# Masks and logits in four 64x64 quarters of the array, and index products in float32

## The edit

Masks and logits are computed in 64x64 quarters of the array. For each pair of heads, four small products with contraction rows 0 to 63 or 64 to 127 write partitions 0 to 63 or 64 to 127 of the two heads' banks; two of the mask's quarters need the selection with its halves exchanged, so a copy of it (`hidden_x`) is made by DMA. A logit now has six of the nine part products (48 rows and 3 of bound, instead of 72 and 3; the three of the smallest parts are left out), and the operands are held twice, in the lower and the upper half of the partitions. The index operands are no longer split into parts: they are kept in float32, for the first sequence in SBUF and for the others through memory, and one float32 product a head with 64 rows takes the place of three bfloat16 passes with 128, two heads in the two row halves. One relu then covers two heads. In the last sequence TensorE masks two heads of a group (before, one) and VectorE the other two in one instruction.

```diff
-KROWS = PARTS * PARTS * DK
+HALF = P // 2
+Q_RUNS = (3, 2, 1)
+KROWS = sum(Q_RUNS) * DK
...
-UNMASKED = 1
+UNMASKED = 2
 RING = 4
-EARLY = 2 * IH
+EARLY = IH
...
-QK_DMAS = 3 + 5
-INDEX_DMAS = 6 + 4
+QK_DMAS = 2 * 2 * len(Q_RUNS)
+BOUND_DMAS = 2 * 2
+INDEX_DMAS = 2
...
-        self.iq_op = sb("iq_op", [P, 2, 3, IH, BANK], BF16)
-        self.ik_op = sb("ik_op", [P, 2, 2, S], BF16)
+        self.idx = sb("idx", [P, 3, S], F32)
...
+            cols = slice(BANK * half, BANK * (half + 1))
+            sp.dma_start(self.idx[:, 0:2, cols], t["index"][b, :, 0:2, cols]).then_inc(self.s_iqk[half], 16)
+            sp.dma_start(self.idx[:, 2, cols], t["index"][b, :, 2, cols]).then_inc(self.s_iqk[half], 16)
...
-        if c >= 2 or later(n):
-            pe.wait_ge(self.s_relu, NCHUNK * n + c - 1)
-        qc = slice(P * (i % 4), P * (i % 4) + P)
-        for m, kc in enumerate((0, 0, 1)):
-            last = self.nc.tensor.matmul(self.dots_ps[:, c % 2, 0:wd], self.iq_op[:, half, m, h, qc],
-                                         self.ik_op[:, half, kc, c0:c0 + wd], start=(m == 0), stop=(m == 2))
+        i, c0, wd, d = CHUNKS[c]
+
+        for half in range(2):
+            if c == half * HALF_CHUNKS:
+                if isinstance(n, int) and n == 0:
+                    pe.wait_ge(self.s_made, 3 * half + 3)
+                else:
+                    pe.wait_ge(self.s_iqk[half], 16 * INDEX_DMAS * n)
+
+        if c >= 1 or not isinstance(n, int):
+            pe.wait_ge(self.s_relu, NCHUNK * n + c)
+        for e in range(2):
+            rows = slice(ID * e, ID * e + ID)
+            last = self.nc.tensor.matmul(self.dots_ps[:, e, 0:wd], self.idx[rows, d, P * i:P * (i + 1)],
+                                         self.idx[rows, 2, c0:c0 + wd], start=True, stop=True)
         last.then_inc(self.s_dots, 1)
...
-        r = self.relu[:, c % 4, 0:wd]
-        self.nc.scalar.activation(r, self.dots_ps[:, c % 2, 0:wd], ACT.Relu).then_inc(self.s_relu, 1)
+        if c >= 2 or not isinstance(n, int):
+            act.wait_ge(self.s_relu_used, 2 * (NCHUNK * n + c - 1))
+        at = 2 * (c % 2)
+        self.nc.scalar.activation(self.relu[:, at:at + 2, 0:wd], self.dots_ps[:, :, 0:wd],
+                                  ACT.Relu).then_inc(self.s_relu, 1)
...
-    G = PARTS * DK
-    for rep in range(PARTS):
-        sp.dma_start(q_op[G * rep:G * rep + G, r].rearrange("p h t -> p (h t)"), q).then_inc(s_qk[r], 16)
-        cut = DK * (PARTS - rep)
-        sp.dma_start(k_op[G * rep:G * rep + cut, r].rearrange("p h t -> p (h t)"), k[rep:]).then_inc(s_qk[r], 16)
-        if rep:
-            sp.dma_start(k_op[G * rep + cut:G * rep + G, r].rearrange("p h t -> p (h t)"),
-                         k[:rep]).then_inc(s_qk[r], 16)
+    for e in range(2):
+        at = HALF * e
+        for part, n in enumerate(Q_RUNS):
+            q_dst = q_op[at:at + DK * n, r].rearrange("p h t -> p (h t)")
+            sp.dma_start(q_dst, q[0:n]).then_inc(s_qk[r], 16)
+            k_dst = k_op[at:at + DK * n, r].rearrange("p h t -> p (h t)")
+            sp.dma_start(k_dst, k[part:part + 1].broadcast_to([n, DK, HL * S])).then_inc(s_qk[r], 16)
+            at += DK * n
...
+            def keep_index(n, a):
+
+                if n >= 3:
+                    act.wait_ge(s_st[1], 16 * (n - 2))
+                act.wait_ge(s_mm[1], NINDEX * n + MADE[SPLIT[a]])
+                dst = sel.idx[:, a - 2, BANK * n:BANK * (n + 1)] if n < 2 else kept[:, a - 2]
+                nc.scalar.copy(dst, ps[:, BANK_OF[SPLIT[a]]]).then_inc(s_made, 1)
...
-                if m < NA:
-                    rest_of(m, 2)
-                    rest_of(m, 3)
...
-                if m < NA:
-                    rest_of(m, 4)
...
-                    middle(m, 2)
-                    middle(m, 3)
...
-                if m < NA:
-                    low(m, 2)
-                    low(m, 3)
...
+            def store_index(n):
+
+                if n >= 2:
+                    cols = slice((n % 2) * BANK, (n % 2 + 1) * BANK)
+                    sp.wait_ge(s_made, 3 * n + 3)
+                    sp.dma_start(t["index"][n // 2, :, :, cols], kept[:]).then_inc(s_st[1], 16)
...
+            def swap_halves(b, v):
+
+                wait_turned(sp, b, v)
+                g = int(v >= 2)
+                j = 2 * v - 4 * g
+                cols = slice(P * max(4 * g, j), P * (4 * g + 4))
+                for e in range(2):
+                    here, there = slice(HALF * e, HALF * e + HALF), slice(HALF - HALF * e, P - HALF * e)
+                    sp.dma_start(hidden_x[here, j:j + 2, cols], hidden_t[there, j:j + 2, cols]).then_inc(s_swap[v], 16)
...
+                    wait_swapped(pe, b, 2 * g + j // 2)
+                lo, hi = slice(0, HALF), slice(HALF, P)
                 for p in range(2):
                     pair = pair_banks[(2 * k + p) % banks]
 
                     pe.wait_ge(s_p, NPAIR * b + max(2 * k + p + 1 - banks, 0))
-                    for e in range(2):
-                        if 2 * p + e < hidden_heads:
+                    masked = 2 * p < hidden_heads
+                    if masked and not isinstance(b, int):
+                        for e in range(2):
                             nc.tensor.matmul(pair[:, e, 0:wd], identb[:], hidden_t[:, j, t0:t0 + wd],
                                              start=True, stop=False)
-                    for e in range(2):
-                        last = nc.tensor.matmul(pair[:, e, 0:wd], k_op[:, r, 2 * p + e, P * j:P * (j + 1)],
-                                                q_op[:, r, 2 * p + e, t0:t0 + wd],
-                                                start=(2 * p + e >= hidden_heads), stop=True)
+                    elif masked:
+                        for e, rows, out in ((0, lo, lo), (0, hi, hi), (1, lo, hi), (1, hi, lo)):
+                            hid = (hidden_t, hidden_x)[e]
+                            nc.tensor.matmul(pair[out, e, 0:wd], identb[rows, rows], hid[rows, j, t0:t0 + wd],
+                                             start=True, stop=False)
+                    for e, at, out in ((0, 0, lo), (0, HALF, hi), (1, 0, hi), (1, HALF, lo)):
+                        rows = slice(at, at + KC)
+                        keys = slice(P * j + out.start, P * j + out.stop)
+                        last = nc.tensor.matmul(pair[out, e, 0:wd], k_op[rows, r, 2 * p + e, keys],
+                                                q_op[rows, r, 2 * p + e, t0:t0 + wd],
+                                                start=not masked, stop=True)
...
-                for p, heads in ((1, slice(UNMASKED, 2)), (2, slice(2, HL))):
-                    dve.wait_ge(s_p, NPAIR * b + 2 * k + p)
-                    w = probs[:, k % PB, heads, 0:wd]
-                    bias = hidden_t[:, j, t0:t0 + wd].rearrange("p (o t) -> p o t", o=1)
-
-                    nc.vector.scalar_tensor_tensor(w, bias.broadcast_to([P, heads.stop - heads.start, wd]), -1.0, w,
-                                                   ALU.is_ge, ALU.mult).then_inc(s_mask, 1)
+                dve.wait_ge(s_p, NPAIR * b + 2 * k + 2)
+                w = probs[:, k % PB, UNMASKED:HL, 0:wd]
+                bias = hidden_t[:, j, t0:t0 + wd].rearrange("p (o t) -> p o t", o=1)
+
+                nc.vector.scalar_tensor_tensor(w, bias.broadcast_to([P, HL - UNMASKED, wd]), -1.0, w,
+                                               ALU.is_ge, ALU.mult).then_inc(s_mask, 1)
...
```

More of the change, by code:

```diff
@@ L205, in load @@
         for half in range(2):
[L206 to L215, removed]
@@ L258, in combine @@
         nc = self.nc
-        i, c0, wd, h = CHUNKS[c]
+        i, c0, wd, d = CHUNKS[c]
         dst = self.index[:, i % RING, c0:c0 + wd]
-        weight = self.iw_cur[:, i, h:h + 1]
-        if h == 0 and c0 == 0 and (i >= RING or later(n)):
+        if d == 0 and c0 == 0 and (i >= RING or not isinstance(n, int)):
             pool.wait_ge(self.s_sel, TILES * n + i - RING + 1)
[L265 to L279, removed]
-            else:
[L281 to L285, removed]
@@ L286, in combine @@
-        if h == IH - 1 and c0 + wd == P * (i + 1):
+        for e in range(2):
+            h, x = 2 * d + e, 2 * c + e
+            weight = self.iw_cur[:, i, h:h + 1]
+            r = self.relu[:, x % 4, 0:wd]
+            if self.weighed_by_act(n):
+                if h:
+                    pool.wait_ge(self.s_weighed, x + 1)
+                    if h > 1:
+                        pool.wait_ge(self.s_relu_used, x)
+                    term = self.relu[:, (x - 1) % 4, 0:wd] if h == 1 else dst
+                    nc.gpsimd.tensor_tensor(dst, term, r, ALU.add).then_inc(self.s_relu_used, 2 if h == 1 else 1)
+            else:
+                pool.wait_ge(self.s_relu, NCHUNK * n + c + 1)
+                chain.step()
+                if h == 0:
+                    last = nc.gpsimd.tensor_scalar(dst, r, weight, 0.0, ALU.mult, ALU.add)
+                else:
```

(29 more changed lines are left out.)

172 lines of the change are left out of this document (73 added, 99 removed).

## The program it belongs to

```python
dots = jnp.einsum('bthd,bsd->bths', iq, ik)                      # 4 index heads of 64
index_scores = jnp.sum(jax.nn.relu(dots) * iw[..., None], axis=2)
masked_scores = jnp.where(causal[None], -1000000000.0, index_scores)
_, top_idx = jax.lax.top_k(masked_scores, TOP_K)                 # 64
bias = jnp.where(top_mask[:, None], 0.0, NEG_INF)
logits = jnp.einsum('bhtd,bhsd->bhts', Q, K) / jnp.sqrt(jnp.float32(D_K)) + bias   # 16 heads of 8
attn = jax.nn.softmax(logits, axis=-1)
out = jnp.einsum('bhts,bhsd->bhtd', attn, V)
x = x + out.transpose(0, 2, 1, 3).reshape(B, S, D) @ wo_w.T
x = x + gelu(layernorm(x) @ w1 + b1) @ w2 + b2
```

## Where the time went without the edit

| | |
|---|---|
| median of 3 runs | 852.24 us (852.08 to 853.91) |
| the profiled execution | 854.91 us, span 853.2 us |
| TensorE busy | 703.3 us, 82% |
| VectorE busy | 585.3 us, 69% |
| ScalarE busy | 522.5 us, 61% |
| GpSimd busy | 338.0 us, 40% |
| mean granted TensorE clock | 0.916 |
| stores that close the sequences 0, 2 and 3 start at | 380.6, 661 and 757.7 us |

### Its profile

One profiled execution on the slowest core, in us unless ns is written; L12 is line 12 of the kernel. 1 busy time (PEld: TensorE's weight loads), 2 busy tenths in 40 slices (PEclk: granted clock), 3 DMA queues, 4 the chain that ended last, 5 costly groups with the idle time before them and its releaser, 6 DMA issues. The chain is left out here.

```text
span 853.2 us, 13558 instructions
## 1 busy us (share of the span) xinstructions
PE 703.3 (82%) x4439; PEld 321.4 (38%) x4500; DVE 585.3 (69%) x1307; ACT 522.5 (61%) x868; POOL 338.0 (40%) x413
## 2 busy tenths in 40 slices
PE   3676545655179999998999998999999899968997
PEld 1333222322043443334344334343433333335774
DVE  7458579899708686874775974669597777744442
ACT  2367547732157777666777676777766887744442
POOL 5366637643349773017967003976500000001000
PEclk9687757976589999999999999999999999987999
DMA  4492332117600101372010056010110511002211
GB/s 141 119 240 75 112 117 86 47 60 168 160 1 2 47 11 56 64 188 71 3 56 24 33 122 166 36 34 24 52 35 31 154 59 54 5 32 81 74 50 38
DMA packets 49364, 62.43 MB, mean 73 GB/s; under 512 B 3584, under 2 KB 43920, under 8 KB 46992
## 3 DMA queue, kind: packets, MB, share of 16 engines
q1 hardware_dynamic: 48720, 59.48, 24.7%
q0 software_dynamic: 576, 2.10, 0.6%
HBM read 43.20 MB, written 18.35 MB: 72 GB/s over the span
## 5 line engine op out<-in xcount | busy, mean ns | idle before, releaser
L1142 ACT ACTIVATE probs<-ps_s 128x1024 f32<-128x1024 f32 (+3 forms) x352 | 268.6, 814 | 79.1 <-PE ps_s L1024 78.1
L305 DVE MAX8 best<-index 128x8 f32<-128x256 f32 (+7 forms) x256 | 180.4, 745 | 31.3 <-DVEq L168 31.3
L308 DVE MATCH_REPLACE8 index<-best,index 128x256 f32<-128x256 f32 (+7 forms) x256 | 187.9, 741 | 0.0
L1024 PE MATMUL ps_s<-q_op,k_op 75*128 75x512 bf16 (+3 forms) x704 | 169.6, 327 | 1.4 <-issue 1.1
L1043 PE MATMUL ps_o<-probs,v_op 128*32 128x512 f32 (+3 forms) x1536 | 163.4, 498 | 5.1 <-ACT out_t L1149 5.0
L231 PE MATMUL dots_ps<-ik_op,iq_op 128*128 128x512 bf16 (+3 forms) x557 | 120.7, 346 | 39.4 <-ACT relu L242 36.3
L1021 PE MATMUL ps_s<-hidden_t,identb 128*128 128x512 bf16 (+3 forms) x570 | 142.0, 325 | 6.4 <-issue 2.8
L242 ACT ACTIVATE relu<-dots_ps 128x512 f32<-128x512 f32 (+3 forms) x192 | 92.4, 491 | 48.4 <-PE dots_ps L231 36.7
L284 POOL TENSOR_TENSOR index<-index,relu 128x512 f32<-128x512 f32 (+3 forms) x108 | 108.0, 1000 | 9.0
L231 PEld LDWEIGHTS dots_ps<-ik_op,iq_op 128*128 128x128 bf16 x576 | 47.1, 101 | 116.2 <-ACT relu L242 60.6
L1024 PEld LDWEIGHTS ps_s<-q_op,k_op 75*128 75x128 bf16 x704 | 66.3, 98 | 50.4 <-issue 1.4
(11 more groups left out here) (92 smaller groups left out, 744.3 us busy)
## 6 DMA issues: line engine op xcount, KB each, us to landing
iq_op<-iq_parts SPq DMA_DIRECT2D x48, 256.0 KB, 6.1
q_op<-q_parts SPq DMA_DIRECT2D x48, 192.0 KB
iq_parts<-parts SPq DMA_DIRECT2D x16, 384.0 KB, 2.6
k_op<-k_parts SPq DMA_DIRECT2D x32, 128.0 KB
q_parts<-parts SPq DMA_DIRECT2D x8, 384.0 KB, 2.7
k_parts<-parts SPq DMA_DIRECT2D x8, 384.0 KB, 2.8
k_op<-k_parts SPq DMA_DIRECT2D x16, 192.0 KB
xs<-in_x SPq DMA_DIRECT2D x8, 256.0 KB, 4.5
```

Source lines behind the costliest of these rows:

```text
L305: chain.mark(nc.vector.max(self.best[:, e], scores))
L308: chain.mark(nc.vector.match_replace(scores, self.best[:, e], scores, TAKEN))
L1024: last = nc.tensor.matmul(pair[:, e, 0:wd], k_op[:, r, 2 * p + e, P * j:P * (j + 1)], q_op[:, r, 2 * p + e, t0:t0 + wd], start=(2 * p + e ...
L1142: nc.scalar.activation(probs[:, k % PB, 2 * p:2 * p + 2, 0:wd], pair_banks[(2 * k + p) % banks][:, :, 0:wd], ACT.Exp, scale=LOGIT_SCALE).t ...
```

## Measured

Slower: a run takes 5.5% more time than it did.

The changed kernel takes 900.56 us, median of 4 runs (897.54 to 901.72), beside 853.08 us (852.08 to 854.24) for the kernel before on the same chip. The ratio is 1.0551, 95% interval 1.052 to 1.0582: 47 us slower, where 94 us faster was forecast.

A forecast was written before the change was run, and what follows sets the result against it. It took TensorE to bound the three attention batches that also select, with no engine full ahead of 240 us. Three times 22 us, 6 from the last batch and 22 from the first stage made 94 less: 758 us, range 715 to 802.

The forecast's parts named there:

- TensorE's work in attention shrinks, to about 112 us in a batch that also selects: Attention batches that also select: TensorE's busy time falls from about 136 us to about 112 us a batch.
- Quarters overlap: four in 0.29 us, a pair in 0.58: Masks and logits: eight quarter products a pair take 0.58 us instead of 0.86, giving back 20 us a batch.
- 1.07 was forecast: Index products of two heads: from six passes of 0.21 us to about 1.07 us, giving 4 us a batch.
- the rival that quarters run one after another, for 1070 us: Masks and logits: sixteen passes a step for eight, about 62 us more a batch; any slower result had chance 0.06.
- The batch follows TensorE, 118 us for 112 busy, the copies being "some lost": Selecting batches: TensorE busy about 112 us, batch time 118 us after losses to mutual waits and the selection's new copies.
- A milder loss by the clock, near 800 us: Batches: shorter work might leave TensorE idle and lower its granted clock, ending near 800 us; no separate chance given.
- Each of the three batches that also select takes 22 us less: Three attention batches that also select: from 140 us to 118 us each, 66 us in all.
- VectorE's 101 us a batch are near enough to cost mutual waits: Selecting batches: VectorE's 101 us of work is close enough to TensorE's 112 that some gain is lost.
- Six us from the last batch: Last attention batch, 97 us before: TensorE has fewer passes but ScalarE's exponentials stay, so 6 us less.
- Twenty-two us from the first stage: Ahead of 240 us: subtractions, the casts around them and a trip through memory go, 22 us less.
- VectorE's 16 us of subtractions: First stage, where VectorE has the most work, 78%: 24 of its subtractions go, 16 us.

## Looking back

### Why the prediction was wrong

The forecast was 758 us, 94 less than before; the changed kernel took 900.56, 47 more. **The main cause is that TensorE waits for transfers.** The masks in quarters need a copy of the selection with its halves exchanged, right at the start of each sequence. Its first part is issued behind the next index operands, its second behind twelve transfers of operands as well, and in the last sequence behind the loads of the final stage too. TensorE stands still meanwhile: 69.2 us for the copies and 14.7 us for operands, 83.9 us in attention, where no wait for a transfer showed before. With the copies issued first the kernel took 863.38 us: 37 of the 47 us are their place in the queue. With a relu for each index head besides, in place of one for two, it took 855.31 us, which undoes the loss to within the interval.

Step by step:

- *TensorE's work in attention shrinks, to about 112 us in a batch that also selects.* It held nearly. TensorE is busy 115 to 120 us in each of the three stretches that take such a batch, 135 to 136 before, although its granted clock there was 0.84 to 0.90 for 0.98 to 1.00:

```profile
226.00:364.00 138.00, 115.42 (x1312) 37.99 (x1312) 94.83 (x216) 95.11 (x134) 67.70 (x96) 0.90 0.20 57
364.00:518.00 154.00, 119.14 (x1317) 39.56 (x1318) 98.42 (x223) 95.25 (x135) 68.05 (x96) 0.86 0.22 64
518.00:672.00 154.00, 119.70 (x1308) 39.49 (x1308) 96.82 (x221) 94.62 (x133) 67.09 (x95) 0.84 0.18 56
672.00:804.00 132.00, 85.68 (x1030) 27.13 (x1030) 55.12 (x77) 75.95 (x109) 1.83 (x3) 0.82 0.21 61
```

 These are the windows of the changed kernel by sequence (us, PE, PEld, DVE, ACT and POOL busy, granted clock, DMA share, GB/s).

- *Quarters overlap: four in 0.29 us, a pair in 0.58.* Right in kind, and too careful in size: a pair of 512 columns takes 0.46 us at the full clock, for 0.86 before. The index products of two heads take 1.13 us, where 1.07 was forecast. So the rival that quarters run one after another, for 1070 us, was wrong. The gain needs quarters throughout: with whole masks beside quarter logits, which need no copy, a pair takes 0.88 us, TensorE is busy 501 us of attention, and the kernel took 866.19 us.

- *The batch follows TensorE, 118 us for 112 busy, the copies being "some lost".* This step failed. It allowed 6 us a batch for all mutual waits and the copies; TensorE's idle time in sequences 1 and 2 is about 35 us each (154 less 119). The profile of before showed TensorE 96 to 98% busy, and the forecast took that as a property of the kernel, when it rested on transfers that were all in time. The copy has little slack: the rows that it moves are selected late in one sequence and wanted at the start of the next. At the start of sequence 1 its second part was issued from 378.07 us on, wanted at 386.19 and there at 397.39. Its cost was never worked out from the queue, where the operand load (24 parts of 64 KB, 1.5 MB) stood in the program ahead of it.

- *A milder loss by the clock, near 800 us.* The clock did fall, but as a sole cause it is too small: even so TensorE's busy time in attention is 54.7 us under that of before, and what grew is its idle time, from 25.0 to 132.7 us. TensorE ran at a granted clock of 0.98 to 1.00 all through attention before; after the change it runs at 0.50, the lower of its two levels (1.2 of 2.4 GHz), behind a long wait, as in this window right behind the wait of 11.2 us:

```profile
397.40:410.00 12.60, 9.65 (x40) 2.81 (x40) 2.71 (x13) 5.06 (x6) 6.47 (x10) 0.50 0.01 3
```

 There the index products of two heads take 2.08 us in place of 1.13. The lower clock follows the waits. With copies first the clock is 0.91 and 0.90 in sequences 1 and 2, and TensorE's busy time in attention hardly falls, 439 to 435 us; what falls is its idle time.

- *Each of the three batches that also select takes 22 us less.* That failed, too, where hardly anything waits for a copy. With the copies first, sequences 1 and 2 take 140 and 137 us, 140 each before, by the stores that close them. TensorE is busy 114 to 117 us of it. The rest is waiting for operands (38.3 us over all of attention), for the exponential (20.8) and for the relu (22.3). A shorter TensorE runs into ScalarE and into transfers that were hidden behind it. The joint relu of two heads adds to this: the next index product can't start before one relu has read both banks. The stretch from the fifth to the twelfth of a sequence's 48 steps, with most of the index products, grew from 32.8 to 36.9 us in sequence 2 though TensorE's own work in it fell from 31.56 to 29.68 us, here the changed kernel:

```profile
554.40:591.30 36.90, 29.68 (x252) 8.81 (x248) 15.60 (x46) 22.11 (x30) 30.68 (x42) 0.82 0.04 10
```

 With a relu for each head this stretch takes 32.5 to 32.6 us again, as before. The kernel got back 8 us by it once the copies were first (855.31 us), and 4 to 6 us without (894.45, not clear of the spread by itself). In the same stretch GpSimd is busy 30.7 us; leaving out its weighting for three of four heads, in a kernel with the transfers reordered, shortened the stretch from 36.2 to 38.2 us to 33.3 to 33.8. So the joint relu and GpSimd's pace hold it up together.

- *VectorE's 101 us a batch are near enough to cost mutual waits.* It is not VectorE's selection that costs them: with half of the selection's rounds left out, in a kernel with an operand load on GpSimd's queue, sequences 1 and 2 took 146 us each for 148.

- *Six us from the last batch.* It went from 96 to 127 us, by the closing stores. One wait of 26.4 us for a copy stands in it, behind the operand load and the final stage's loads. With copies first it is 119 us: then TensorE waits 15.8 us for an operand load, which was issued right behind the copies, ahead of the final stage's loads, and still landed only about 23 us after its last issue.

- *Twenty-two us from the first stage.* Less than half of it came. The transposes of the first selection start at 222.8 us for 233.3, the first mask product at 230.3 for 237.4: 10.5 us, of which the wait of 5.25 us for the first copies takes a part back. VectorE's 16 us of subtractions went, as forecast, but that share of its work was not all on the path: in the stretch from 60 to 155 us VectorE fell from 74 to 62 us busy and TensorE is no fuller, 49 us for 56.

Why do copies of 64 to 128 KB land up to 18.9 us after their issue? While TensorE waited 11.2 us for one, the transfer engines were busy to 0.22 and moved 68 GB/s: most of them stood idle. With the operand load cut into one transfer for each part of eight rows, in the same order and with the same bytes, that wait fell to 3.4 us at 131 GB/s, all waits for copies from 69.2 to 49.0 us, and the kernel took 884.45 us. This points to a load that is spread over few engines, with what is queued behind it on those engines waiting. The Trainium skill, "DMA: Bandwidth & Descriptors", says in the section "Queues, rings and completion order" that each engine takes its descriptors in ring order, and in "Why a DMA increments its semaphore by 16 and not by 1" that the number of engines is the largest up to 16 that divides the slowest sizes other than 1 of both sides. By this rule, as an estimate, the transfers of three or two parts run on 3 or 2 engines and those of one part, eight rows, on 8. The share of 0.22, about 3.5 of 16 engines, fits that, though no trace here names the engine of a transfer. The shape of the operand load is not the whole cause: the 25 us wait of the last sequence didn't change with the load cut up, and its second half, from 695 to 708 us in the changed kernel, has the transfer engines busy to 0.72.

What stays open: no order that was tried had copies and operands both in time. With the copies first the span fell by about a microsecond for each microsecond of wait, 35.8 for 36.9; at that rate the changed kernel without such waits would end near 820 us (an estimate, 900.0 less 83.9, and some back for ScalarE). Splitting the loads and issuing the copies first were not tried together. How much of the remaining idle time is the lower clock, and how much ScalarE, was not separated.

### What to carry to other kernels

When a change needs a new transfer, price it from the queue that will carry it: when can it be issued, what stands ahead of it in order, and how soon is it wanted. An engine that is 97% busy can hide its transfers only as long as it is that busy; here its work in attention was cut by a tenth, and the waits behind it became the path. Before trusting a gain on one engine, list for each of its waits the slack that the profile shows today, and subtract the gain from it.

### What the runs showed of the hardware

- Quarter products lose their gain beside whole ones. With whole masks and quarter logits a pair takes 0.88 us at the full clock, all whole 0.86, all quarters 0.46. A sum of the parts, 0.43 and 0.22, would be 0.65. The Trainium skill, "TensorEngine Tiling (Array Packing)", Key Properties, says that changing the tiling mode drains TensorE; these 0.23 us a pair agree with it.
- A small transfer can take 10 us and more while the transfer engines are mostly idle: a copy of 128 KB landed 15.2 us after its issue, and in the 11.2 us that TensorE waited for it the engines' busy share was 0.22. The wait was 3.4 us when the load ahead of it was split, with the same bytes.
- Moving a load to another queue didn't free the first: with the operand load on GpSimd's queue single copies landed up to 22.4 us after their issue, 18.9 in the changed kernel.
